# Turning the running inverse on VectorE instead of TensorE and ScalarE

## The diff under test

`x` was written by 16 TensorE transposes and four ScalarE copies per level. Now VectorE writes it, one instruction per group (`turned`): it transposes each 32x32 square of `y` in its place, from SBUF to SBUF. For `y`, whose other squares are zero, that is the transpose. VectorE issues a group's turn one group behind the subtraction (or, before the first level, behind the first `y`), and none behind the last level's. TensorE now waits for `x` before the second product, and for the masks alone and `y` before the first.

```diff
--- before.py
+++ after.py
@@ -997,7 +997,7 @@
         up = ctx.enter_context(nc.psum_tensor("tr_up", [P, 4, 512], F32))
         S_ = {n: sem(f"tr_{n}") for n in (
             "bd", "kk_full", "kk_out", "kq_full", "gm_out", "y1", "b_lvl", "t_full", "t_out", "d_full", "y_out",
-            "xT_full", "x_out", "kq_out", "uz_full", "u0_out", "z_out", "zT_full", "zT_out", "k_eta", "kz", "m_full", "w_base", "m_out",
+            "x_out", "kq_out", "uz_full", "u0_out", "z_out", "zT_full", "zT_out", "k_eta", "kz", "m_full", "w_base", "m_out",
             "p_full", "p_out", "w_full", "w_out", "zw_full", "u_out", "qw_full", "o1_out", "in_full", "in_out", "w_carry", "tmpy")}
         ident4 = t.ident[:].unsqueeze(1).broadcast_to([P, 4, P])
         four = lambda ap: ap.rearrange("p (h d) -> p h d", h=4)
@@ -1026,6 +1026,7 @@
                 for n in range(NL):
 
                     for f in range(FT):
+                        wait("b_lvl", (tok * NL + n) * FT + f + 1)
                         if n == 0:
                             wait("y1", tok * FT + f + 1)
                             wait("kk_out", tok * FT + f + 1)
@@ -1033,17 +1034,11 @@
                             wait("y_out", (tok * NL + n - 1) * FT + f + 1)
                         for h in range(HF):
                             r = slice(h * P, (h + 1) * P)
-                            mm = pe.transpose(lo[:, f, r], y[:, f, r], t.ident[:])
-                        mm.then_inc(S_["xT_full"], 1)
-                    for f in range(FT):
-                        wait("b_lvl", (tok * NL + n) * FT + f + 1)
-                        wait("x_out", (tok * NL + n) * FT + f + 1)
-                        for h in range(HF):
-                            r = slice(h * P, (h + 1) * P)
                             mm = pe.matmul(lo[:, f, r], bm[:, f, r], y[:, f, r], start=True, stop=True)
                         mm.then_inc(S_["t_full"], 1)
                     for f in range(FT):
                         wait("t_out", (tok * NL + n) * FT + f + 1)
+                        wait("x_out", (tok * NL + n) * FT + f + 1)
                         if n == 0:
                             wait("kq_out", tok * FT + f + 1)
                         for h in range(HF):
@@ -1125,9 +1120,6 @@
                     wait("kq_full", tok * FT + f + 1)
                     act.activation(gm[:, f, :], up[:, f, :], ACT.Copy).then_inc(S_["kq_out"], 1)
                 for n in range(NL):
-                    for f in range(FT):
-                        wait("xT_full", (tok * NL + n) * FT + f + 1)
-                        act.activation(x[:, f, :], lo[:, f, :], ACT.Copy).then_inc(S_["x_out"], 1)
                     for f in range(FT):
                         wait("t_full", (tok * NL + n) * FT + f + 1)
                         act.activation(tt[:, f, :], lo[:, f, :], ACT.Copy).then_inc(S_["t_out"], 1)
@@ -1166,6 +1158,10 @@
                     dve.tensor_tensor(four(bm[:, f, :]), four(kk[:, f, :]), spread(t.level[n]), ALU.mult)\
                        .then_inc(S_["b_lvl"], 1)
 
+            def turned(f):
+
+                dve.transpose(x[:, f, :], y[:, f, :]).then_inc(S_["x_out"], 1)
+
             def own_u(tok):
                 wait("zw_full", (tok + 1) * NC)
                 dve.tensor_tensor(u[:], u0[:].rearrange("p f n -> p (f n)"), up[:, 0, :], ALU.subtract)\
@@ -1175,22 +1171,29 @@
                 own_columns(0, f)
             for tok in range(TT):
 
-                for f in range(FT + 1):
+                for f in range(FT + 2):
                     if f < FT:
                         wait("kk_out", tok * FT + f + 1)
                         dve.tensor_tensor(four(tmp[:, f, :]), four(kk[:, f, :]), spread(t.up1), ALU.mult)\
                            .then_inc(S_["tmpy"], 1)
-                    if f:
+                    if 0 < f <= FT:
                         wait("tmpy", tok * FT + f)
                         dve.tensor_tensor(four(y[:, f - 1, :]), ident4, four(tmp[:, f - 1, :]), ALU.subtract)\
                            .then_inc(S_["y1"], 1)
+                    if f >= 2:
+                        wait("y1", tok * FT + f - 1)
+                        turned(f - 2)
                 level_squares(tok, 0)
                 for n in range(NL):
                     if n + 1 < NL:
                         level_squares(tok, n + 1)
-                    for f in range(FT):
-                        wait("d_full", (tok * NL + n) * FT + f + 1)
-                        dve.tensor_tensor(y[:, f, :], y[:, f, :], up[:, f, :], ALU.subtract).then_inc(S_["y_out"], 1)
+                    for f in range(FT + 1):
+                        if f < FT:
+                            wait("d_full", (tok * NL + n) * FT + f + 1)
+                            dve.tensor_tensor(y[:, f, :], y[:, f, :], up[:, f, :], ALU.subtract).then_inc(S_["y_out"], 1)
+                        if f and n + 1 < NL:
+                            wait("y_out", (tok * NL + n) * FT + f)
+                            turned(f - 1)
                     if tok + 1 < TT:
                         own_columns(tok + 1, n)
```

## The program it belongs to

```python
def step(W, qkv_t):
    q_t, k_t, v_t = qkv_t
    out_t = jnp.einsum('bhij,bhj->bhi', W, q_t)
    err = jnp.einsum('bhij,bhj->bhi', W, k_t) - v_t
    W = W - eff_lr * jnp.einsum('bhi,bhj->bhij', err, k_t)
    return (W, out_t)
W0 = jnp.zeros((B, H, D, D), x.dtype)
_, outs = jax.lax.scan(step, W0, (qT, kT, vT))
```

## Baseline

| | before |
|---|---|
| median of 3 runs | 2343.17 us (2341.39 to 2345.66) |
| the profiled execution's own time | 2341.38 us |
| its span in the trace | 2339.6 us |
| PE busy | 2235.0 us, 96% |
| DVE busy | 1815.1 us, 78% |
| ACT busy | 916.0 us, 39% |
| granted TensorE clock, mean | 0.982 of full speed |

### Its profile

How to read it: one execution, slowest core, us unless ns; L and a number is a source line. 1 busy time by engine, 2 the same in 40 slices (tenths; PEclk the granted TensorE clock), 3 DMA queues, 4 the chain that set the end, 5 groups by cost and what they waited for, 6 DMA issues and landing times. The chain is left out here.

```text
span 2339.6 us, 38349 instructions
## 1 busy us (share of the span) xinstructions
PE 2235.0 (96%) x15560; PEld 1588.2 (68%) x15560; DVE 1815.1 (78%) x2359; ACT 916.0 (39%) x1305; POOL 428.4 (18%) x404
## 2 busy tenths in 40 slices
PE   5999999999998999999999999999989999979887
PEld 4888888888884555555555555555477889868676
DVE  4899999999998887877778787878746767662676
ACT  3323333233334455455455455545424232423321
POOL 0555555554533100000000000000030000024000
PEclk9999999999998999999999999999999999989898
DMA  6656566565545433343444333443220000070100
GB/s 162 190 190 202 195 195 202 190 207 180 177 158 196 128 121 120 124 126 118 126 119 120 121 125 118 127 123 119 66 68 19 1 1 1 1 252 5 50 1 18
DMA packets 152847, 278.56 MB, mean 119 GB/s; under 512 B 16224, under 2 KB 28512, under 8 KB 152672
## 3 DMA queue, kind: packets, MB, share of 16 engines
q1 hardware_dynamic: 152672, 276.11, 37.5%
HBM read 165.69 MB, written 110.36 MB: 118 GB/s over the span
## 5 line engine op out<-in xcount | busy, mean ns | idle before, releaser
L528 DVE TENSOR_TENSOR sums<-sums,probs 128x1024 f32<-128x1024 f32 x496 | 607.2, 1225 | 174.6 <-ACT probs L561 174.3
L561 ACT ACTIVATE probs<-sc 128x1024 f32<-128x1024 f32 x512 | 488.3, 1028 | 452.0 <-PE sc L587 452.0
L327 DVE TENSOR_REDUCE maxima<-sc 128x2 f32<-128x1024 f32 x512 | 598.0, 1225 | 51.6 <-PE sc L366 51.6
L384 PE MATMUL work_k<-ctxT,wkv 64*128 64x512 f32 x2304 | 612.0, 390 | 3.8 <-ACT ctxT L334 3.8
L386 PE MATMUL work_v<-wkv,ctxT 64*128 64x512 f32 x2304 | 612.0, 390 | 0.0
L386 PEld LDWEIGHTS work_v<-wkv,ctxT 64*128 64x128 f32 x2304 | 425.8, 185 | 79.5
L599 PE MATMUL po<-probs,v 128*64 128x512 f32 x2048 | 467.5, 598 | 0.0
L384 PEld LDWEIGHTS work_k<-ctxT,wkv 64*128 64x128 f32 x2304 | 425.8, 185 | 6.3 <-ACT ctxT L334 5.4
L584 PE MATMUL sc<-q,k_hi 64*128 64x512 f32 x2048 | 419.4, 407 | 0.7 <-ACT max_rows L554 0.7
L599 PEld LDWEIGHTS po<-probs,v 128*64 128x64 f32 x2048 | 135.7, 136 | 267.1 <-issue 196.5
L584 PEld LDWEIGHTS sc<-q,k_hi 64*128 64x128 f32 x2048 | 192.1, 185 | 145.0 <-issue 102.2
(11 more groups left out here) (235 smaller groups left out, 2354.5 us busy)
## 6 DMA issues: line engine op xcount, KB each, us to landing
keys_hi<-k_hi SPq DMA_DIRECT2D x128, 256.0 KB, 2.0
keys_lo<-k_lo SPq DMA_DIRECT2D x128, 256.0 KB, 2.4
values<-v_out SPq DMA_DIRECT2D x32, 1024.0 KB, 4.8
k_hi<-keys_hi SPq DMA_DIRECT2D x128, 256.0 KB, 2.7
k_lo<-keys_lo SPq DMA_DIRECT2D x128, 256.0 KB, 3.0
v<-values SPq DMA_DIRECT2D x128, 256.0 KB, 2.7
ctx_raw<-in_ctx SPq DMA_DIRECT2D x32, 768.0 KB, 9.6
w_raw<-in_L_attn_w SPq DMA_DIRECT2D x8, 1024.0 KB, 13.1
```

What stands on the lines that cost most here:

```text
L327: dve.tensor_reduce(t.maxima[:, j, qt, :, g], sc[:, m % 2], AX.X, ALU.max).then_inc(sc_free, 1)
L384: k = pe.matmul(work_k[:, pair % 2, :], t.wkv[upper, a, c, g * P:(g + 1) * P], ctxT[upper, j % 2, b, c, :], start=first, stop=last)
L528: dve.tensor_tensor(s, s, probs[:, i % PS], ALU.add).then_inc(sum_dve, 1)
L561: act.activation(probs[:, i % PS], sc[:, i % SS], ACT.Exp, scale=SCALE).then_inc(p_done, 1)
```

## A guess before measuring

TensorE sets the pace before; VectorE was to limit the middle levels after. +1.5 us for three tiles and -2.5 for the last sum to -1 us against 2343.17: predicted 2343 us, 2337 to 2356.

## On the chip

The edit hardly moved the run time (+0.3%).

The changed kernel takes 2349.68 us (2348.43 to 2351.61, 8 runs) against 2342.65 us (2341.39 to 2345.66, 8 runs): 1.003 times the time of before, 95% interval 1.002 to 1.0041, so 7.0 us slower. The profiled execution took 2348.49 us by its own time.

The account below looks back on a forecast made before the run.

Parts of the forecast that it names:

- the term for the start: Before each tile's first level product: about three turns go in between, so the product starts about 2 us later.
- a turn takes as long as any full-width operation of VectorE: On VectorE: the new 128x512 turn priced at 0.63 us, an estimate from full-width operations following each other at 0.62 us.
- VectorE becomes the limit in tiles 0 to 2: Middle levels: masks, subtractions, turns and the next tile's columns take VectorE 9.4 us a level, more than today's 8.89.
- +0.5 for each of the two middle levels and -2.5 for the rest: Tiles 0 to 2: with +2 for the start, these make about +0.5 us per tile, +1.5 for three.
- the last tile, with no columns to build, wins more: Token tile 3: VectorE needs 7.4 us a level; three levels give back 1.5 us each, minus 2 at the start: -2.5 us.
- The way to the slower side: A turn not pipelined takes 0.9 us; 60 on VectorE's path add 16 us, giving 2358 us; slower given 0.29.
- +8 for four starts: Start of each of the four tiles: the first product about 2 us later behind the turns.
- -9 for the levels: Levels of all four tiles: +0.5 for each of two middle levels and -2.5 over the rest in tiles 0 to 2; three times -1.5 in tile 3.

## Looking back

### Why the prediction was wrong

The forecast was 2343 us, 1 us less and nothing that can be measured; measured were 2349.68 us, 7.0 more, a ratio of 1.003 (1.002 to 1.0041), so slower clear of noise.

The main cause is TensorE's clock in the first product of every tile. Before, TensorE made its 16 transposes while VectorE prepared the masks. With the transposes gone and VectorE's turns put ahead of the masks, it had nothing to do for 4.2 us (5.1 in tile 0). The granted clock fell to half in that gap, or just behind it in the last tile, and the second level product came 5.3 to 6.4 us after the first instead of 3.7: 8.9 us over four tiles. With 36 transposes a tile put into the gap, whose results nobody reads, that took 3.7 us in every tile and the kernel 2339.86 us, 9.8 less than the changed one and 3.0 less than before.

The Trainium skill, "TensorE: Matmul & The Clock Gate", Part 1, says that "the default state is throttled, and activity releases the throttle"; the traces agree: 0.58 of full clock behind the gap, 1.00 with the gap filled.

Step by step:

- The step that failed is the term for the start. The forecast charged 2 us a tile because the masks, and with them the first product, come later behind the turns. As a delay that was right: the first product starts 1.86 us later in tiles 1 to 3, and with the masks ahead of the turns it starts at the old point. But the wait was priced as a delay alone. It is also a pause of TensorE, which the removed transposes had filled, and the pause has a price of its own, 2.2 us a tile, paid behind it, which the forecast put at nothing. The trace of before showed such a price, after a wait of 4.08 us ahead of tile 0.
- That a turn takes as long as any full-width operation of VectorE, 0.63 us, was right: queued turns and subtractions follow each other at 0.60 to 0.63 us, and a turn alone lasts 0.70.
- That VectorE becomes the limit in tiles 0 to 2, at 9.4 us a level instead of 8.9, was right for one of the two middle levels. From first product to first product the third level took 9.23 us in tile 0 (1811.11 - 1801.88), but the second only 7.87 (1801.88 - 1794.01). From the second product to the values' product those tiles won 2.1 us each (30.25 to 28.2), where the forecast had 1.5. That it came so close is in part luck: it had +0.5 for each of the two middle levels and -2.5 for the rest, and tile 0 shows -1.0, +0.3 and -1.4.
- That the last tile, with no columns to build, wins more was right: forecast 4.5 us (three levels at 7.4), measured 5.2. TensorE stayed the limit there, at 7.15 us a level. With the next tile's columns left out everywhere, tiles 0 to 2 took 25.0 us too, and the kernel 2339.34 us.
- The way to the slower side was named as a turn of 0.9 us. The time did come out slower, but not by that: the turn was 0.63.

The forecast's sum was +8 for four starts and -9 for the levels. The traces show +7.0 and -11.4, and +8.9 for the slow first products, which the sum did not have. With the gap filled, the first two are what is left, and 3.0 us less than before was measured. The whole of the change's gain is in the later levels: with only the first level's transposes and copies put back, the kernel took 2333.27 us, 9.6 us less than before (ratio 0.9961, 0.9947 to 0.9974).

### What to carry to other kernels

When work is taken off TensorE, look at what the rest of its queue waits for at that point: a transpose that looks like overhead may be what keeps the clock up across a wait. Price a new gap of a few us twice, as the delay and as the next products at half clock, and keep off-engine work out of the stretch where TensorE waits; move it only where TensorE has other products to run, and put what the very next product needs (here the masks) first in the queue.

### What was not expected of the hardware

A gap of 2.4 us was enough for a fall. With the masks put ahead of the turns, TensorE waited 2.36 us in tiles 1 to 3 (2.74 in tile 0), and in the profiled execution the clock fell each time about as the product began; the second product came 5.13 to 5.17 us after the first in all four tiles. Before the change no wait at this place was over 0.52 us and the clock never fell there. Nor did it fall in the changed kernel behind waits of 1.54 us ahead of the fourth level (1.00 in tiles 0 to 2).

How much a gap costs varies with the same instructions: the first product's 32 matmuls took 5.3, 5.6, 6.2 and 6.4 us behind gaps of 4.2 to 5.1 us. They differ in when the clock moved: in tile 1 it had fallen over a microsecond before the product began and was back 5.2 us into it, in tile 3 it fell 1.0 us into the product and was back 4.5 us into it. And the values' stage, in which TensorE waits some 2 us in pieces in every kernel, ran at full clock in all tiles before, but at 0.94 in tile 2 of the changed kernel (1.6 us more) and in tiles 0 and 1 of the kernel with the first level put back. What decides there between a fall and none stays open.
